# Moving the weight-tile transposes ahead of the output product in an attention loop

**Profiler page.** The page is one execution under the profiler, slowest core; times in us unless marked ns, Lnnn a source line. Parts: engine busy times, 40 slices in busy tenths (PEclk is TensorE's granted clock), DMA queues, the critical chain, the costliest instruction groups (busy, mean ns, idle before and its releaser), DMA issues. The chain is left out here.

```text
span 2235.8 us, 36387 instructions
## 1 busy us (share of the span) xinstructions
PE 1924.2 (86%) x12995; PEld 1167.9 (52%) x13071; DVE 1517.3 (68%) x2603; ACT 586.8 (26%) x1149; POOL 831.8 (37%) x665
## 2 busy tenths in 40 slices
PE   3527899989699947898888889599999999999998
PEld 1214555455577735676777767344444444444443
DVE  1176677652588855878787787377777777777774
ACT  0121221221466633333333333111111111111110
POOL 0154424430232344546455554133333333333332
PEclk8757999999899978999999999899999999999999
DMA  9573412210888857656565654233233233322322
GB/s 316 187 246 95 142 48 99 98 49 24 270 271 278 276 154 145 149 139 151 135 164 130 163 139 84 78 87 74 66 72 69 63 69 70 70 66 61 70 62 51
DMA packets 360950, 278.29 MB, mean 124 GB/s; under 512 B 249414, under 2 KB 278086, under 8 KB 360592
## 3 DMA queue, kind: packets, MB, share of 16 engines
q1 hardware_dynamic: 350704, 255.40, 42.8%
q0 software_dynamic: 10144, 21.53, 3.4%
HBM read 164.32 MB, written 60.34 MB: 100 GB/s over the span
## 5 line engine op out<-in xcount | busy, mean ns | idle before, releaser
L2138 PE MATMUL bank<-gateT,xqT 128*128 128x512 bf16 x1150 | 266.6, 381 | 26.9 <-DMA xqT<-mxb 20.8
L2138 PE MATMUL bank<-upT,xqT 128*128 128x512 bf16 x1200 | 275.3, 379 | 0.0
L2152 PE MATMUL bank<-downT,mhT 128*128 128x512 bf16 x1200 | 269.1, 381 | 6.6 <-DMA mhT<-hb 6.6
L2138 PEld LDWEIGHTS bank<-gateT,xqT 128*128 128x128 bf16 x1200 | 117.5, 98 | 167.9 <-DMA xqT<-mxb 20.9
L2019 POOL TENSOR_TENSOR hq<-hr,hscale 128x1024 f32<-128x1024 f32 x50 | 95.6, 1913 | 292.7 <-DVE hr L2100 292.7
L2152 PEld LDWEIGHTS bank<-downT,mhT 128*128 128x128 bf16 x1200 | 117.9, 98 | 150.0 <-DMA mhT<-hb 7.1
L2138 PEld LDWEIGHTS bank<-upT,xqT 128*128 128x128 bf16 x1200 | 117.4, 98 | 141.6
L2090 DVE TENSOR_TENSOR hraw<-mact,bank 128x512 f32<-128x512 f32 x100 | 68.3, 683 | 128.3 <-ACT mact L2053 128.3
L1841 PE MATMUL bank<-wT,oT 128*100 128x512 bf16 x384 | 97.7, 409 | 57.8 <-issue 55.2
L2053 ACT ACTIVATE mact<-bank 128x512 f32<-128x512 f32 x100 | 59.3, 593 | 320.9 <-PE bank L2138 320.9
L1280 PE MATMUL bank<-xsT,gu 128*128 128x256 bf16 (+1 forms) x1152 | 130.1, 275 | 14.8 <-DVE gu L1195 14.0
(11 more groups left out here) (246 smaller groups left out, 3607.2 us busy)
## 6 DMA issues: line engine op xcount, KB each, us to landing
crow<-in_ctx SPq DMA_DIRECT2D x32, 512.0 KB, 6.8
arow<-in_ctx SPq DMA_DIRECT2D x32, 512.0 KB, 5.6
gu_raw<-in_L_ffn_w_gate SPq DMA_DIRECT2D x16, 704.0 KB
gu_raw<-in_L_ffn_w_up SPq DMA_DIRECT2D x16, 704.0 KB
slots_d<-zeros SPq DMA_DIRECT2D x4, 2048.0 KB, 13.7
xs<-slots_d SPq DMA_DIRECT2D x16, 512.0 KB, 4.8
down_raw<-in_L_ffn_w_down SPq DMA_DIRECT2D x16, 512.0 KB
eout_d<-eo SPq DMA_DIRECT2D x32, 256.0 KB, 2.1
```

The source lines that it names most:

```text
L2138: ins = pe.matmul(bank[2 * u + v][:, :], xqT[k][:, a, c, :], w[:, h, c, i0:i0 + D], start=n == 0, stop=n == 11)
L2152: ins = pe.matmul(bank[6 + k][:, :].rearrange("p (r q) -> p r q", r=4), hT[j][:, a, c, :], downT[:, h, 2 * j + c // 4:16:4, c % 4, :], sta ...
```

**Timings so far.**

| what | value |
|---|---|
| median of 3 runs | 2238.03 us (2237.67 to 2240.88) |
| the profiled execution | 2237.67 us, its span 2235.8 us |
| PE busy | 1924.2 us (86%) |
| DVE (VectorE) busy | 1517.3 us (68%) |
| POOL (GpSimd) busy | 831.8 us (37%) |
| ACT (ScalarE) busy | 586.8 us (26%) |
| mean granted TensorE clock | 0.942 of full speed |
| tile transposes (L1861), first and last start | 870.7 and 1411.5 us |

**Computes.**

```python
q = einsum('bsd,ed->bse', x, wq)                       # x: layer-normed, 32 x 100 x 512
k = concatenate([ctx, einsum('bsd,ed->bse', x, wk)], axis=1)   # 361 + 100 keys
v = concatenate([ctx, einsum('bsd,ed->bse', x, wv)], axis=1)
attn = softmax(einsum('bqd,bkd->bqk', q, k) / sqrt(512))
x = x + tanh(g) * einsum('bqd,ed->bqe', einsum('bqk,bkd->bqd', attn, v), wo)
...
gate = mx(x2d) @ mx(gate_w).T      # mx: blocks of 32 rounded to fp8 and scaled back
up = mx(x2d) @ mx(up_w).T          # gate_w, up_w: 2048 x 512
```

**Modification.** The four transposes of the weight tile move from behind the transposes of prob and of the rows to directly behind the scores, ahead of the output product. Their waits (`w_dq`, and `w_lo` of the tile two back) move with them. The orders of the other engines stay as they are.

```diff
                     if i == 0:
                         pe.wait_ge(qk_lo, t * 8 + 8)
                     score(b)
+                    turn_tile(b)
                     if b >= 1:
                         output(b - 1)
                     turn_prob(b)
                     if b + NB < B:
                         turn_rows(b + NB)
-                    turn_tile(b)
                     if i == 0:
                         new_values(b + 1)
                     elif b + 1 < B:
                         new_values(b + 1)
                         project(t + 1)
```

**After the run.** Change in run time: +0.61%.

The changed kernel took 2251.82 us (median of 5 runs, 2250.08 to 2255.43); the kernel before, on the same chip, took 2237.67 us (2235.05 to 2240.88). The ratio is 1.0061, with a 95% interval of 1.0048 to 1.0074: about 14 us slower, where 2238.8 us and at most 2243 us had been forecast. The profiled execution of the changed kernel has a span of 2245.8 us against 2235.8 us.

The account below looks back on a forecast made before the run. VectorE was taken to set the pace in the attention stage, with TensorE meeting it twice per pair. A net 0 to 0.15 us a pair, times 15 pairs, added 0 to 2 us: 2238.8 us, range 2236 to 2243.

Parts of the forecast that it names:

- the arithmetic of the order: Between projections: output product 0.71 us late; 0.44 and 0.15 to 0.18 us come back; projection about 0.1 us later.
- 0 to 0.15 us a pair: Net loss claimed for each pair of batches in the attention stage; over 15 pairs, 0 to 2 us.
- VectorE should still be busy with earlier work: Attention stage: VectorE's inputs (pT, xgT, the tile) come up to 0.7 us later, while it still has earlier work.
- The other side: Attention stage: late output product delays what VectorE reads, losing 0.5 us a pair, 7.5 us, to 2245.5 us; slower: 0.20.

**Why the prediction was wrong: the output product ran at half clock more often, and each time at a higher price.**

**The main cause.** The change cost 14.2 us because TensorE's granted clock fell to half at 14 output products of 32 instead of 6 (one profiled execution of each kernel), and because each such product lengthened its pair of batches by 1.3 us instead of 0.6 us. In the 14 distances between projections these extra times sum to 17.4 us after and 3.6 us before, a difference of 13.8 us. With dense, useless matmuls put into the idle time of the changed kernel the clock stayed full through the whole attention loop, and the kernel took 2236.37 us instead of 2251.82 us, with the transposes still in their new place.

**Right: the arithmetic of the order.** The forecast had the transposes wait for GpSimd's rescaled tile, the output product start some 0.7 us late, and most of that come back because the transposes no longer stood ahead of the new values and the row transposes no longer waited for axn. Where the clock is full, that is what happens: 6.62 us from GpSimd's product to the projection against 6.61 us before, and 35.34 us for a pair in both kernels. The forecast of 0 to 0.15 us a pair holds for every pair without a low clock.

**Wrong: no term for the clock.** All durations came from one batch that ran at full clock throughout, as if every batch were like it. The profile before showed otherwise: the 12 matmuls of the output product take 2.76 us in the batch that was read, but the mean of one matmul over the loop was 409 ns against 379 ns for the identical shape in the new values. That difference pointed at matmuls at half clock, right behind the idle time into which the change moved work: the group was busy for 97.7 us, against 88.1 us once the idle time was filled and the clock stayed full. The Trainium skill ("TensorE: Matmul & The Clock Gate", Part 1, "What's actually happening") says that the clock has the two levels 1.2 and 2.4 GHz and that how busy the engine has been recently decides between them. The trace agrees: 1.86 us of idle TensorE, then a mean clock of 0.71 and 0.63, the output product 4.25 us, and full clock again after it.

**Wrong: "VectorE should still be busy with earlier work".** The forecast took a delay of up to 0.7 us on VectorE's inputs as free. It is free at full clock: VectorE reaches pT after it is ready. But the low-clock output product adds 1.3 to 1.7 us on top (4.05 to 4.45 us instead of 2.76 in the kernel before, 4.25 instead of 2.75 in the changed batch shown). Before, VectorE's queue hid all but 0.6 us a time; with 0.7 us of that margin used up, VectorE waited 1.34 us. In sum its waits for pT grew from 5.9 to 21.9 us. Three kernels give the size of this term: only the wait for the tile put ahead of the output product (0.24 us late for what follows it) made a fall cost 0.84 us, the transposes put right behind the output product (0.44 us late) 1.03 us, the full change (0.7 us late) 1.3 us. Each is the 0.6 us of before plus the delay. With 6 falls this alone would have been 6 x 0.7 = 4.2 us; the other 9.6 us of the 13.8 come from the falls being more.

**The other side was named with the wrong mechanism.** The forecast's strongest rival was that the late output product delays what VectorE reads, with a loss of 0.5 us in every pair, 7.5 us in all. The loss lies in single batches and is absent from the others; that its mean over the pairs, 0.9 us, is of that order is chance.

**What stays open: why 14 falls and not 6.** The wait alone left 6 of them. With 0.43 us of useless dense matmuls behind the wait there were 9, with 0.46 us of useless transposes 10, at nearly the same time (2250.86 and 2250.28 us), so the kind of work made no difference that these two kernels resolve. The Trainium skill ("TensorE: Matmul & The Clock Gate", Part 4, "PE-mode transpose") says that transposes do not count as TensorE activity the same way as matmuls; the 9 against 10 neither need that nor rule it out, since the pairs of those two kernels also were 0.3 us longer than those of the changed kernel. Where the falls lie says more (a pair is an even batch and then an odd one). In the kernel before all 6 are in even batches, behind 2.27 us of idle TensorE. In the changed kernel 10 are in even batches, behind 2.5 us, and 4 in odd ones; three of these 4 come right after a fall in the even batch, behind 1.86 us of idle time. In the kernel before the idle time at that place was 1.2 us, and in the two kernels with useless work 1.5 us, and no fall followed. The distances in the changed kernel repeat over four pairs (36.6, 38.1, 36.6, 35.3 us). That a fall, by delaying VectorE, changes the idle times that follow and so brings the next one sooner would fit, but no run tried it.

**What to carry to other kernels.**

Before moving work into an idle gap of TensorE, compare the mean duration of the matmuls behind the gap with that of the same shape elsewhere: if it is longer, as 409 against 379 ns here, some of them already run at the lower clock, and a change that is neutral at full clock may still lose. Price a delay by the margin it uses up as well as by the path it is on: 0.7 us that was free in most batches doubled the cost of every disturbed one. And read several repetitions of a loop, an unusually long one among them, before one of them stands for all.

**What the runs showed of the hardware that was not expected.**

In the kernel before, the granted clock halved at 6 of 32 output products, each behind 2.26 to 2.28 us of idle TensorE, and did not at eight others behind 2.27 to 2.30 us. Some falls of the changed kernel came behind only 1.86 us. Work without use was cheaper than the gap: 7 matmuls a batch, 53.6 us of TensorE's time in all, kept the clock full through the attention loop and made the changed kernel 15.5 us faster (2251.82 to 2236.37 us) and the kernel before 3.0 us faster (2237.43 to 2234.4 us).
